# Third layer of a four-layer graph network: when a chunk's logits are finished, and how the layer's end is divided among the engines

## What was changed

In the third layer PE turns two groups, then makes the six wide products of both, twice a chunk, and then the narrow products and the turn of the logits of that same chunk; before, the wide products ran one group behind the turns, and the narrow ones came inside the next chunk. ACT's list follows: while it weights chunk c it now does the second half of chunk c+1, its logits, and the first half of chunk c+2; before it did, beside weighting chunk c, all of chunk c+2 but the last group's relus, and in the middle of it the logits of c+1. In the last chunk ACT weights four heads and DVE two, instead of two and four. At the layer's end the last row's maxima are turned once on PE and spread by six small products, in place of six diagonal matrices from DVE, and the masks and maxima that DVE laid between its last thirteen sums come behind them; the second mask follows the product with the scaled rows. The first use of this exchange, in the second layer, has its few steps in the new order as well. The core of the diff:

```diff
+        def turned_max_v(e):
+
+            e.wait_ge(S["mt"], 1)
+            v.tensor_copy(mend_tiles(H, B2)[1][0:H, 0, :], PS[3][0:H, 0:P]).then_inc(S["mv"], 1)
...
+        def mend_parts_v(e, c, L, Tl, heads, base):
+
             aw = heads * 65
             fr, dgm, mk, Ts, mseg, mc, Mx, w1, w2 = mend_tiles(heads, base)
             e.wait_ge(S[f"t{L}"], NC - 1)
+            if L == 1:
+                v.tensor_scalar(dgm[:, 0, :], ident[:], Tl[:, aw:aw + 1], None, op0=ALU.mult).then_inc(S["mv"], 1)
+            e.wait_ge(S["mv"], 5 * L - 4)
+            e.wait_ge(S["mp"], 2 * L - 1)
+            mend_max_v(e, c, heads, base, En, mseg)
+            c.hold()
+            v.tensor_tensor(mseg, Tl[:, aw:aw + heads], mseg, ALU.subtract).then_inc(S["mv"], 1)
             e.wait_ge(S["ma"], 3 * L - 2)
             Tv = Tl[:, 0:aw].rearrange("p (h d) -> p h d", h=heads)
             v.tensor_tensor(Ts.rearrange("p (h d) -> p h d", h=heads), Tv, bc(mseg.unsqueeze(2), [P, heads, 65]),
                             ALU.mult).then_inc(S["mv"], 1)
+            mend_max_v(e, c, heads, base, CTn, mc)
...
         def mend_soft_t(e, L, heads, base):
             aw = heads * 65
             fr, dgm, mk, Ts = mend_tiles(heads, base)[0:4]
-            e.wait_ge(S["mv"], (L - 1) * 5 + heads)
-            for i in range((heads + 2) // 3):
-                k_ = min(3, heads - 3 * i)
-                m = t.matmul(PS[i][:, 0:k_ * P], ones[:], dgm[:, 3 * i:3 * i + k_, :].rearrange("p a b -> p (a b)"),
-                             start=True, stop=True)
-            m.then_inc(S["mp"], 1)
-            e.wait_ge(S["mv"], (L - 1) * 5 + heads + 2)
+            if L == 2:
+                e.wait_ge(S["am"], NCH)
+                t.transpose(PS[3][0:H, 0:P], T2[:, aw:aw + H], ident[:]).then_inc(S["mt"], 1)
+            e.wait_ge(S["mv"], 5 * L - 4)
+            if L == 1:
+                t.matmul(PS[0][:, 0:P], ones[:], dgm[:, 0, :], start=True, stop=True).then_inc(S["mp"], 1)
+            else:
+                for h in range(H):
+                    m = t.matmul(PS[h // 3][:, h % 3 * P:(h % 3 + 1) * P], bc(ident[0:H, h:h + 1], [H, P]), dgm[0:H, 0, :],
+                                 start=True, stop=True)
+                m.then_inc(S["mp"], 1)
+            e.wait_ge(S["mv"], 5 * L - 2)
             t.matmul(PS[2][:, 0:aw], Cq[:], Ts, start=True, stop=True).then_inc(S["mp"], 1)
...
         def pe_t(e, c, ch):
-            if ch == 0 and c:
+            if ch == 3 and c:
                 e.wait_ge(S["ae"], c)
             for q in range(NGR):
                 u = c * NGR + q
-                e.wait_ge(S["ar"], 3 * u + 3)
+                if ch < 3:
+                    e.wait_ge(S["ar"], 3 * u + ch + 1)
                 w_, m_ = (A8[:, ch, :], RL2[:, u % 5, ch * 512:(ch + 1) * 512]) if ch < 3 else (Vm[:], XT2[:, u % 6, :])
-                m = t.matmul(PS[6][32 * q:32 * q + 32, :], w_, m_, start=(ch == 0), stop=(ch == 3))
-            if ch == 3:
+                m = t.matmul(PS[6][32 * q:32 * q + 32, :], w_, m_, start=(ch == 3), stop=(ch == 2))
+            if ch == 2:
                 m.then_inc(S["pe"], 1)
...
         def chunk2_t(e, c):
 
-            for q in range(NGR):
+            for q in (0, 2):
                 u = c * NGR + q
                 pt_t(e, u)
-                if u == 0:
-                    continue
-                for ch in range(3):
-                    pm_t(e, u - 1, ch)
-                    if c and q == 1:
-                        pe_t(e, c - 1, ch)
-                if c and q == 1:
-                    pe_t(e, c - 1, 3)
-                    pf_t(e, c - 1)
+                pt_t(e, u + 1)
+                for k in (u, u + 1):
+                    for ch in range(3):
+                        pm_t(e, k, ch)
+            for ch in (3, 0, 1, 2):
+                pe_t(e, c, ch)
+            pf_t(e, c)
 
         def chunk2_a(e, c, i):
 
-            q, k = divmod(i, 4)
             if i == 16:
-                if c:
-                    pe_a(e, c - 1)
-                return
-            if i == 17:
-                if c:
-                    pf_a(e, c - 1)
-                return
-            u = c * NGR + q
-            if k == 0:
-                pt_a(e, u)
-            elif u:
-                pm_a(e, u - 1, k - 1)
-
-        A_ORDER = (0, 1, 2, 3, 4, 5, 6, 7, 16, 17, 8, 9, 10, 11, 12, 13, 14, 15)
...
+        def heads2(c):
+
+            return 2 if c == NCH - 1 else HV
...
-            for h in range(HV):
+            for h in range(heads2(c)):
...
-            j, h = divmod(i - 1, H - HV)
-            h += HV
+            j, h = divmod(i - 1, H - heads2(c))
+            h += heads2(c)
             s.activation(Sv[:, j, h * 65:h * 65 + D], xsv(c)[:, j, 0:D], ACT.Copy, scale=pe_[:, h, j:j + 1]).then_inc(S["ap"], 1)
...
-                e.wait_ge(S["p2"], p2_end(c))
-            e.wait_ge(S["ap"], 33 * c + 1 + 2 * (j + 1))
+                e.wait_ge(S["p2"], p2_end(c) - HV + heads2(c))
+            e.wait_ge(S["ap"], 33 * c + 1 + (H - heads2(c)) * (j + 1))
...
-                    if c == NCH - 1 and j < 13:
-                        if j == 0:
-                            e.wait_ge(S["am"], NCH)
-                        mend_max_v(e, vc, 2, T2, H, B2, j)
+                    if c == NCH - 1 and j == 1:
+                        turned_max_v(e)
                 if c + 1 < NCH:
                     px2(e, c + 1)
 
         def layer2_a(e):
-            for c in range(2):
-                for i in A_ORDER:
-                    chunk2_a(e, c, i)
-            exp2_a(e, 0)
-            at = 0
-            for n, i in enumerate(A_ORDER):
-                chunk2_a(e, 2, i)
-                while at * 18 < (n + 1) * 33:
-                    px2_a(e, 0, at)
-                    at += 1
-            for c in range(NCH - 1):
-                if c == NCH - 3:
-                    for ch in range(3):
-                        pm_a(e, NCH * NGR - 1, ch)
-                exp2_a(e, c + 1)
+            for i in range(18):
+                chunk2_a(e, 0, i)
+            for i in range(8):
+                chunk2_a(e, 1, i)
+            for c in range(NCH):
+                exp2_a(e, c)
                 at = 0
-                for n, i in enumerate(A_ORDER):
-                    if c + 3 < NCH:
-                        chunk2_a(e, c + 3, i)
-                    elif c == NCH - 3 and n in (7, 9):
-                        (pe_a if n == 7 else pf_a)(e, NCH - 1)
-                    while at * 18 < (n + 1) * 33:
-                        px2_a(e, c + 1, at)
+                for i in range(18):
+                    if c + 1 < NCH and i < 10:
+                        chunk2_a(e, c + 1, i + 8)
+                    elif c + 2 < NCH and i >= 10:
+                        chunk2_a(e, c + 2, i - 10)
+                    while at * 18 < (i + 1) * (1 + (H - heads2(c)) * CH):
+                        px2_a(e, c, at)
                         at += 1
 
         def layer2_t(e):
             for c in range(NCH):
                 chunk2_t(e, c)
-            for ch in range(3):
-                pm_t(e, NCH * NGR - 1, ch)
-            for ch in range(4):
-                pe_t(e, NCH - 1, ch)
-            pf_t(e, NCH - 1)
...
-            for i in range(6):
-                mend_max_v(e, vc, 1, T1, 1, 14000, i)
-            mend_soft_v(e, vc, 1, T1, 1, 14000)
+            mend_parts_v(e, vc, 1, T1, 1, 14000)
+            mend_soft_v(e, vc, 1, 1, 14000)
...
-            mend_soft_v(e, vc, 2, T2, H, B2)
+            mend_parts_v(e, vc, 2, T2, H, B2)
+            mend_soft_v(e, vc, 2, H, B2)
```

More of the change, by code:

```diff
@@ L113, in build @@
         names += [f"{n}{k}" for k in range(2) for n in ("hoh", "hpe", "cnt", "rv", "rp")]
-        names += ["el", "ep", "ec", "tl", "late", "lin0", "lin3", "rz", "rt", "ra", "ry", "rb", "rc"]
+        names += ["el", "ep", "ec", "mt", "tl", "late", "lin0", "lin3", "rz", "rt", "ra", "ry", "rb", "rc"]
         names += [f"g_{i}" for i in range(2 * NX)] + [f"s_{i}" for i in range(N0)] + [f"x_{i}" for i in range(3)]
@@ L957, in mend_tiles, with mend_max_v @@
             return tiles
[L959 to L967, removed]
-                return
-            if i == heads:
-                e.wait_ge(S["mv"], (L - 1) * 5 + heads)
-                e.wait_ge(S["mp"], 2 * L - 1)
-            i, (msk, res) = (i - heads, (En, mseg)) if i <= heads + nb else (i - heads - nb - 1, (CTn, mc))
-            if i < nb:
+        def mend_max_v(e, c, heads, base, msk, res):
+            fr, dgm, mk = mend_tiles(heads, base)[0:3]
+            for i in range((heads + 2) // 3):
                 k_ = min(3, heads - 3 * i)
@@ L976, in mend_max_v @@
                                                bc(msk[:].unsqueeze(1), [P, k_, P]), ALU.add))
[L977 to L983, removed]
+            c.then(lambda: v.tensor_reduce(res, mk, AX, ALU.max))
+        def turned_max_v(e):
+            e.wait_ge(S["mt"], 1)
```

(55 more changed lines are left out.)

## The program it belongs to

```python
gl = (x @ W_l).reshape(n, H, F_OUT); gr = (x @ W_r).reshape(n, H, F_OUT)   # H = 6, F_OUT = 64
s = leaky_relu(gl[src] + gr[dst], 0.2)
e = einsum('ehf,hf->eh', s, att)               # logits of an edge
m = segment_max(e, dst); p = exp(e - m[dst])
denom = segment_sum(p, dst); alpha = p / (denom[dst] + 1e-16)
out = segment_sum(alpha[:, :, None] * gl[src], dst).mean(axis=1) + bias
return selu(out)
```

## The kernel as it stood

| what | value |
|---|---|
| device time, median of 3 runs (range) | 4817.32 us (4816.1 to 4823.6) |
| the profiled execution's time / its span | 4815.2 us / 4813.4 us |
| busy share of the span: POOL, DVE, PE, ACT | 73%, 59%, 31%, 23% |
| chain that ended last, by engine | POOL 53%, issue 19%, DVE 9%, PE 8%, DMA 6%, ACT 4% |

### Profiler output for the unedited kernel

The page is one execution under the profiler, slowest core; times in us unless marked ns, Lnnn a source line. Parts: engine busy times, 40 slices in busy tenths (PEclk is TensorE's granted clock), DMA queues, the critical chain, the costliest instruction groups (busy, mean ns, idle before and its releaser), DMA issues.

```text
span 4813.4 us, 31348 instructions
## 1 busy us (share of the span) xinstructions
PE 1469.1 (31%) x6543; PEld 749.7 (16%) x6543; DVE 2836.7 (59%) x7361; ACT 1126.8 (23%) x3424; POOL 3536.1 (73%) x3636
## 2 busy tenths in 40 slices
PE   7722100000000000001588888888834010000003
PEld 3612100000000000000233333333323010000002
DVE  4588732224455555556368888888866444444444
ACT  2200000000000000000268888888844000000000
POOL 6777777777777777776777777777744777777776
PEclk9855555555555555555899999999966555555555
DMA  7223222221333333332245556555542222222222
GB/s 275 77 87 105 87 78 79 79 73 39 80 80 80 80 80 80 80 80 63 55 129 210 198 202 214 204 202 204 200 144 56 79 79 78 79 79 78 78 79 75
DMA packets 185942, 529.61 MB, mean 110 GB/s; under 512 B 70454, under 2 KB 75170, under 8 KB 169480
## 3 DMA queue, kind: packets, MB, share of 16 engines
q1 hardware_dynamic: 65816, 395.51, 21.8%
q0 software_dynamic: 117696, 129.81, 14.1%
q10 hardware_dynamic: 2224, 2.13, 0.2%
HBM read 185.57 MB, written 341.44 MB: 109 GB/s over the span
## 4 chain that ended last, share of the span: by engine, by line
POOL 53%; issue 19%; DVE 9%; PE 8%; DMA 6%; ACT 4%; SPq 0%; POOLq 0%; DVEq 0%; ACTq 0%
POOL AR L190 52%; DMA AR<-xt,Si 4%; DVE AR L514 3%; PE ps L680 2%; PE ps L1235 2%; POOL xd L194 2%; ACT AR L1364 2%; PE ps L1219 1%; DMA AR<-y,R 1%; ACT AR L1226 1%; PE ps L587 1%; DVE AR L364 1%; DVE AR L366 1%; DMA AR<-s,endi 0%; PE ps L372 0%
## 5 line engine op out<-in xcount | busy, mean ns | idle before, releaser
L190 POOL DMA_INDIRECT AR<-xt,Si x2496 | 2415.4, 968 | 809.2 <-issue 738.4
L190 POOL DMA_INDIRECT AR<-y,R x752 | 721.5, 959 | 239.9 <-issue 218.0
L1219 PE MATMUL ps<-AR,WLR 128*128 128x512 f32 x1248 | 619.7, 621 | 17.9 <-ACT AR L1226 17.8
L1378 DVE SCALAR_TENSOR_TENSOR AR<-AR,gf 128x390 f32<-128x390 f32 x780 | 485.8, 623 | 133.7 <-ACT AR L1364 124.0
L1364 ACT ACTIVATE AR<-AR 128x64 f32<-128x64 f32 x1664 | 499.3, 350 | 0.0
L514 DVE SCALAR_TENSOR_TENSOR AR<-AR,gf 128x64 f32<-128x64 f32 x831 | 237.2, 285 | 365.4 <-DMA AR<-y,R 337.4
L1653 DVE TENSOR_TENSOR AR<-AR,ps 128x2048 f32<-128x2048 f32 (+1 forms) x53 | 119.1, 2248 | 541.9 <-DMA AR<-xt,Si 541.9
L1226 ACT ACTIVATE AR<-ps 128x512 f32<-128x512 f32 x624 | 371.9, 596 | 75.3 <-PE ps L1219 73.2
L800 DVE TENSOR_TENSOR AR<-AR,ps 128x512 f32<-128x512 f32 x104 | 66.9, 684 | 436.7 <-DMA AR<-xt,Si 436.7
L1663 DVE SCALAR_TENSOR_TENSOR AR<-AR,gf 128x128 f32<-128x128 f32 x831 | 294.7, 355 | 29.5
L190 POOL DMA_INDIRECT AR<-s,endi x196 | 216.5, 1105 | 76.6 <-issue 65.8
(11 more groups left out here) (326 smaller groups left out, 2934.6 us busy)
## 6 DMA issues: line engine op xcount, KB each, us to landing
s<-AR SPq DMA_DIRECT2D x51, 3168.0 KB
AR<-xd SPq DMA_DIRECT2D x104, 512.0 KB
s<-AR SPq DMA_DIRECT2D x51, 1024.0 KB, 4.0
AR<-xt,Si POOLq DMA_INDIRECT x2496, 2.5
s<-AR SPq DMA_DIRECT2D x53, 512.0 KB, 2.7
s<-AR SPq DMA_DIRECT2D x51, 528.0 KB, 3.1
xd<-AR SPq DMA_DIRECT2D x52, 512.0 KB
y<-AR SPq DMA_DIRECT2D x24, 1024.0 KB, 4.1
```

What stands on the lines that cost most here:

```text
L190: g.indirect_dma_start(out=o, out_offset=None, in_=table, in_offset=bass.IndirectOffsetOnAxis(ap=idx, axis=0)).then_inc(S[sem], 16)
L1219: t.matmul(PS[2 + k % 3][:], WLR[:, ch * P:(ch + 1) * P], XT2[:, u % 6, :], start=True, stop=True).then_inc(S["pm"], 1)
L1378: m = v.scalar_tensor_tensor(out=Sv[:, j, 0:HW], in0=Sv[:, j - 1, 0:HW], scalar=gf[:, c * CH + j:c * CH + j + 1], in1=Sv[:, j, 0:HW], op0= ...
```

## A guess before measuring

The prediction took POOL's gathers, 20.9 us a chunk, to set the pace in the layer's middle; two end terms, together 11 to 14 us, allowing for a few us of lag, became 11 us off: 4806 us, range 4796 to 4822.

## Timing with the edit

The edit hardly moved the run time (-0.23%).

The changed kernel takes 4805.53 us (median of 18 runs, 4801.96 to 4815.63) against 4817.84 us for the kernel before (18 runs, 4811.2 to 4824.55) in the same comparison: 12.3 us less, ratio 0.9977, 95% interval 0.9970 to 0.9985. The profiled execution has a span of 4806.3 us, against 4813.4 us before: the two traces differ by 7.1 us only. The traced execution of the kernel before, at 4815.2 us, was 2.6 us faster than its median, and that of the changed kernel, at 4808.09 us, 2.6 us slower than its own; together with the 7.1 us that makes the 12.3 us. Why executions of one kernel differ by some microseconds is the second half of this story.

The account below looks back on a forecast made before the run.

Parts of the forecast that it names:

- two terms at the layer's end: Third layer's end: a shorter last chunk, 6 us, and its exponentials starting 5 to 8 us sooner; together 11 to 14 us.
- a little for lag: Middle of the layer: the thin margin of ACT against the gathers may cost a few us of lag at the end.
- The middle is paced by the gathers, so only the end can gain: Middle of the layer: POOL's gathers take 20.9 us a chunk, ACT is busy 17.4 and DVE 18.5; gathers get no cheaper.
- The last chunk, 6 us: Last chunk: exponentials to last sum 17 us instead of 23.1; masks and maxima, some 5 us, hide before the neighbour's row.
- The exponentials of the last chunk start 5 to 8 us sooner: Layer's end: chunk 51's exponentials start 5 to 8 us sooner, as chunk 50's no longer stand behind its last half.
- The new order's serial stretch leaves ACT about 3 us idle a chunk: Middle of the layer: narrow products, copy, turn, copy idle ACT 3 us beside 17.4 busy; 20.4 us against 20.9.
- The rival in which the new order falls 0.5 us a chunk behind the gathers: Middle: ACT and PE need 21.4 us a chunk, 26 us over 52 chunks, less 12: 4831 us; slower by over 0.2%: 0.18.
- the gathers' time as a term that the change leaves alone: Middle of the layer: one gather every 1.30 us, 20.9 us a chunk; nothing in the change makes gathers cheaper.

Follow-up runs that it names:

- the new order alone: The changed kernel with the last chunk's division of heads and the masks between the sums as in the kernel before: 4816.80 us, ratio 0.9991.

## Looking back

### Why the prediction was right, and where it was not

The prediction was 4806 us, a gain of 11 us, from two terms at the layer's end less a little for lag; measured were 4805.5 us and a gain of 12.3 us, and 7.8 us when both kernels were timed again. The main cause of the outcome is that the third layer's end got about 14 us shorter: in the traces 7.6 us between the last gather and the last chunk's exponentials (30.6 to 23.0 us) and 6.3 us from there to the last sum (23.1 to 16.8 us). POOL's gathers, which pace the layer, waited for nothing more than before, but they took longer in the changed kernel's traces, by 5.5 to 7 us over the layer, and that took part of the gain back. That the total came out within 1 us is partly luck: the few microseconds that the prediction took off for lag did not come about, and a cost that it did not have, the longer gathers, stood in their place.

- *The middle is paced by the gathers, so only the end can gain.* Right as far as waits go: POOL is busy 76.8 us of 100 before and after and its idle time is the issue gap of 0.30 us; the layer's 832 gathers start one after the other with never more than 0.32 us between them, so none waited for a buffer.
- *The last chunk, 6 us: four heads to ACT, the masks and maxima of the exchange hidden behind the store and the row's fetch.* Right: from the last chunk's exponentials to the last sum 16.8 us instead of 23.1. With only the division of heads put back it took 18.0 us, so 5.05 us are worth the masks moved behind the sums and 1.2 us the heads. ACT's 64 weightings took 15.37 us, 0.240 us each. The masks and maxima ended 5.3 us after the last sum (the estimate was 5), inside the 7.7 us until the neighbour's row was used.
- *The exponentials of the last chunk start 5 to 8 us sooner, since those of the chunk before no longer stand behind the last gathered half.* Right in size when it is counted from the last gather: 23.0 us instead of 30.6, and 22.5 with the new order alone. It is no fixed length: with only the division of heads put back it was 19.8 us, after gathers that had taken 4 us longer. In the middle of the layer the exponentials follow a chunk's last gather by 27.2 us instead of 37.2 (mean of chunks 10 to 49). By the time of the trace they started only 1.8 us sooner (3508.70 against 3510.45), because the last gather came 5.8 us later.
- *The new order's serial stretch leaves ACT about 3 us idle a chunk and the margin is thin.* The idle was 2.2 us a chunk at the copy of the narrow products (0.8 before), and at the gathers' pace of 21.0 us a chunk the margin held: the exponentials' distance to the gathers does not grow from chunk 10 to 49. A lag at the end, for which the prediction took off a few us, did not come about. The rival in which the new order falls 0.5 us a chunk behind the gathers, 26 us in all, would have had to show as a distance that grows from chunk to chunk. Whether the order would keep up with faster gathers was not tested.
- *The step that failed: the gathers' time as a term that the change leaves alone, 20.9 us a chunk before and after.* The gathers' length is no constant. A gather of 0.94 us that starts 0.1 to 0.4 us after the start of one of DVE's 0.62 us sums takes 1.03 to 1.34 us, and how many do depends on the phase between the two engines, that is, on how their starts fall against each other. Over the layer the gathers were busy 833.8 us in the kernel before, 840.8 and 839.3 us in two traces of the changed kernel, 855.7 us in a kernel with the new end alone (heads and masks changed, the order of PE and ACT as before). That last kernel, with the same work list in the middle as before and a measured end shorter by 6.3 us, was 9.3 us slower than the kernel before by the medians. With the sums cut to a sixth of their width all that was gone: 789.9 us on the old kernel and 790.3 with the new end, and 49 us less time on the old kernel.

Is the longer gathering a cost of the new order? The runs don't say so: with the old order and full sums the gathers were busy 833.8, 855.7 and, with DVE's copying of the target rows left out, 850.6 and 852.1 us; with the new one 839 to 845 us in five traces. The last two of the old order come from executions some 20 us slower than their kernels' medians of 4812.80 and 4808.39 us, so one and the same kernel can differ that much between executions; whether its gathers make that difference was not traced. The one trace of the kernel before has the shortest gathers with full sums, and in its 33 timed runs of one comparison it ranged from 4815.5 to 4833.3 us. So the 7 us between the two traces can be a matter of phase alone, but a steady share of the new order in it is not excluded: of the 14 us of the end, the second timing's gain of 7.8 us leaves some 6 missing. That a usual execution of the kernel before gathers some 3 us longer than the traced one, and of the changed kernel some 3 us shorter, is an estimate from how far the traced executions lie from their medians. Why the new end alone falls into step so much more often stays open too, though all of its 11 runs (4826.86 us and more) are above the median of the kernel before: nothing in its list for the middle of the layer differs.

The Trainium skill, page "SBUF — State Buffer", section "Who interferes with whom", says that a VectorE instruction with two SBUF inputs contends with a GpSimd instruction that reads SBUF; the page's section "SBUF: two separate sides" says that whichever of the two starts first has the shared pair of ports for its whole instruction and that the other blocks. The traces agree in the main: the sums have two SBUF inputs, a gather that starts 0.1 to 0.4 us into one is longer, the longer the later the sum ends (0.16, 0.24 and 0.34 us in the mean), and one that starts up to 0.1 us before the sum is not (0.006 us). They differ at the edges: a gather that starts in a sum's first 0.1 us is longer in 6 of 26 cases only, one that starts in its last 0.1 us by 0.003 us, and a sum that starts during a gather takes 0.62 us like the others, so no blocking of the sum shows in its own length. They agree in the counterpart: the 1.2 us products of `px2`, with one input in SBUF and one in PSUM, overlap 203 gathers of the kernel before, and those took 0.949 us. The same section "Who interferes with whom" infers that a `tensor_tensor` with two SBUF inputs does not stall the writing of descriptors; for these indirect gathers under a `scalar_tensor_tensor` with two SBUF inputs the measurement is otherwise, and it decides.

### What to carry to other kernels

Where gathers issued by GpSimd pace a stage, the gain is to be had after the last gather: finish each chunk's chain with its own data, so that the pipeline drains sooner, and move what only the next transfer's result needs into that transfer's wait. When a change of a few microseconds comes out wrong by more than its own size, compare first how long the pacing engine's own instructions took: here the busy time of 832 gathers told where the time had gone, and two kernels with narrower sums showed that the new end was not at fault. And what runs on VectorE while GpSimd issues is a part of the gathers' price: sums cut to a sixth, which leave out work that the layer needs, took 44 us off the gathers, more than three times the change studied here.

### What the runs showed of the hardware that was not expected

- A sum on DVE (128x390 f32, two SBUF inputs, 0.62 us) that starts 0.1 to 0.4 us ahead of an indirect gather on GpSimd lengthens it by 0.10 to 0.38 us, in all 242 such gathers of one trace; a sum that starts 0 to 0.2 us after the gather lengthens it by 0.02 us or less in the mean.
- The two can lock: gather 1.16 us and issue gap 0.30 us make 1.46 us, the time of two sums that start every 0.73 us, and the next gather meets its sum at the same point. 64 gathers of the new end alone had this spacing (1.455 to 1.470 us), 16 of the kernel before.
- Two kernels with the same list of work in the layer's middle differed by 22 us in the gathers' busy time, 834 against 856 us, with no wait on POOL that tells of it. It is seen only in the instructions' own length.
- One kernel, the old one without DVE's copying of the target rows, took 4833.06 us in one execution and 4811.59 to 4820.87 us in nine others, at the same granted clock to within 1%.
